# Two 64-row products for the causal triangle, and the place of the normalisation's broadcasts in the queues

### What does this kernel compute?

```python
xn = _layernorm(x, axis=-1)                       # x: 8 x 2048 x 1024, float32
q, k, v = split(xn @ w_in + b_in)                 # 16 heads of 64
scores = q @ k.T / 8 + slope[h] * (kpos - qpos)   # -inf where kpos > qpos
attn = softmax(scores) @ v @ w_out + b_out
ffn = bitlinear(silu(bitlinear(xn, w_gate)) * bitlinear(xn, w_up), w_down)
# bitlinear: rows quantised to 255 levels, weights to -1, 0, 1 times a scale
y = x + attn + ffn
```

### What does the change do?

The triangle is added by two products of 64 rows each, in the same half of the array as the head's scores. Both halves of the partitions hold a copy of the upper 64 rows of the identity, of its lower 64 rows, of the triangle's upper left 64x64 corner, and of the triangle's lower 64 rows. The first product adds the upper keys' part to the first 64 queries (the rest of that part is zero), the second the lower keys' part to all 128. The constant grows from 128 to 448 columns.

In `ORDER` the four events of a half's normalisation are no longer put in by times set when the half ends. `normalize()` walks the halves: `nrec` 6 us (of the order's own estimate) behind the sums, `nbc` at least 4 us behind `nrec` and only once the half is the first one left, that is behind both `nmul` of the half in front, and `nmul` at least 22 us behind the sums and 10 us behind `nbc`.

```diff
+    def normalize(upto=-1):
+        for half in list(norm):
+            i, forced = half["i"], half["i"] <= upto
+            if half["next"] == "nrec" and (forced or now >= half["sums"] + 6.0):
+                order.append(("nrec", i))
+                half.update(next="nbc", rec=now)
+            if half is not norm[0]:
+                continue
+            if half["next"] == "nbc" and (forced or now >= half["rec"] + 4.0):
+                order.append(("nbc", i))
+                half.update(next="nmul", bc=now)
+            if half["next"] == "nmul" and (forced or now >= max(half["sums"] + 22.0, half["bc"] + 10.0)):
+                order.extend([("nmul", i, 0), ("nmul", i, 1)])
+                norm.pop(0)
@@ pv
-                    while norm and norm[0][1][1] <= 2 * s + qh - 2:
-                        order.append(norm.pop(0)[1])
+                    normalize(2 * s + qh - 2)
@@ the loop over steps
-                while norm and norm[0][0] <= now:
-                    order.append(norm.pop(0)[1])
+                normalize()
...
-                first = max(now, norm[-1][0] - 16.0 if norm else 0.0)
-                norm += [(now + 6.0, ("nrec", i)), (now + 6.0, ("nbc", i)),
-                         (first + 26.0, ("nmul", i, 0)), (first + 27.0, ("nmul", i, 1))]
-                norm.sort(key=lambda entry: entry[0])
-    order.extend(ev for _, ev in norm)
+                norm.append(dict(i=i, sums=now, next="nrec"))
+    normalize(14)
@@ make_consts
+    eye, half = np.eye(128).astype(BFNP), lambda a: np.concatenate([a, a])
+    tri = np.concatenate([half(eye[:64]), half(eye[64:]), half(tri[:64, :64]), half(tri[64:])], axis=1)
@@ pe_score
-            ins = e.matmul(self.P[at["bank"]][0:128, m:m + 128], self.ident, self.tri, start=False, stop=True,
-                           skip_group_check=True)
+            tri = self.tri[64 * loc:64 * loc + 64]
+            e.matmul(self.P[at["bank"]][0:128, m:m + 64], tri[:, 0:128], tri[:, 256:320], start=False, stop=True,
+                     tile_position=(64 * loc, 0), skip_group_check=True)
+            ins = e.matmul(self.P[at["bank"]][0:128, m:m + 128], tri[:, 128:256], tri[:, 320:448], start=False, stop=True,
+                           tile_position=(64 * loc, 0), skip_group_check=True)
```

More of the change, by code:

```diff
@@ L241, in make_consts @@
     tri = np.where(np.arange(128)[:, None] <= np.arange(128)[None, :], 0.0, -30000.0).astype(BFNP)
-    return eb, tri, np.eye(128).astype(BFNP)
+    eye, half = np.eye(128).astype(BFNP), lambda a: np.concatenate([a, a])
+    tri = np.concatenate([half(eye[:64]), half(eye[64:]), half(tri[:64, :64]), half(tri[64:])], axis=1)
+    return eb, np.ascontiguousarray(tri), eye
 def n2T_at(s):
@@ L336, in memory @@
         self.ones_row128 = f(o, 128, 1)
-        self.tri = b(o + 256, 128)
         self.ones_row = b(o + 384, 128, 1)
@@ L340, in memory @@
         self.ident = b(o + 1536, 128)
-        A = (o + 1664 + 15) // 16 * 16
+        self.tri = b(o + 1664, 448)
+        A = (o + 2112 + 15) // 16 * 16
         X = A + 16384
```

### Where does the old version spend its time?

How to read it: one execution, slowest core, us unless ns; L and a number is a source line. 1 busy time by engine, 2 the same in 40 slices (tenths; PEclk the granted TensorE clock), 3 DMA queues, 4 the chain that set the end, 5 groups by cost and what they waited for, 6 DMA issues and landing times.

```text
span 1352.1 us, 19198 instructions; the slowest of 8 cores (1336.6 to 1352.1 us)
## 1 busy us (share of the span) xinstructions
PE 1220.1 (90%) x5517; PEld 515.5 (38%) x5560; DVE 788.9 (58%) x1247; ACT 533.9 (39%) x957; POOL 118.2 (9%) x171
## 2 busy tenths in 40 slices
PE   2879988889987887999999999999997999899996
PEld 1333433333332332233444444444443444344442
DVE  6884234657566689522167779999996445622221
ACT  3665998669756665821445311122210111000000
POOL 3111110210111010100000000000001000000000
PEclk9999998979998888899999999999998999999998
DMA  9376995886767456999755636464538346388881
GB/s 189 119 175 150 239 238 145 230 206 212 207 184 221 162 165 189 157 179 231 282 164 165 173 115 162 144 172 123 149 98 202 66 110 136 84 186 187 173 216 47
DMA packets 289477, 228.19 MB, mean 169 GB/s; under 512 B 239840, under 2 KB 242272, under 8 KB 289376
## 3 DMA queue, kind: packets, MB, share of 16 engines
q1 hardware_dynamic: 256176, 176.34, 51.0%
q0 software_dynamic: 30896, 42.23, 14.0%
q10 hardware_dynamic: 2304, 8.39, 1.8%
HBM read 184.72 MB, written 50.46 MB: 174 GB/s over the span
## 4 chain that ended last, share of the span: by engine, by line
PE 71%; DVE 13%; issue 6%; DMA 5%; ACT 2%; SPq 1%; DVEq 1%; POOL 0%; ACTq 0%; POOLq 0%
PE pb L620 30%; PE pb L638 16%; PE pb L696 6%; PE pb L712 6%; PE pb L731 5%; PE pb L599 4%; PE pb L718 2%; DVE ar L1045 2%; DVE ar L1049 1%; DMA s_rec<-ar 1%; DVE ar L917 1%; PE pb L567 1%; DVE ar L925 1%; DVE ar L952 1%; ACT ar L823 1%
## 5 line engine op out<-in xcount | busy, mean ns | idle before, releaser
L620 PE MATMUL pb<-ar 128*128 128x512 fp8e4 x2048 | 446.3, 380 | 2.8 <-DVE ar L967 1.6
L823 ACT ACTIVATE ar<-pb,ar 128x512 bf16<-128x512 f32 (+3 forms) x522 | 269.7, 607 | 118.7 <-PE pb L718 76.7
L620 PEld LDWEIGHTS pb<-ar 128*128 128x128 bf16 x2048 | 200.0, 98 | 247.5 <-issue 9.9
L638 PE MATMUL pb<-ar 128*128 128x512 fp8e4 x1024 | 225.3, 383 | 10.9 <-DMA ar<-s_n 7.0
L798 ACT ACTIVATE ar<-pb,ar 128x512 f32<-128x512 f32 x128 | 88.0, 688 | 364.5 <-PE pb L620 364.5
L712 PE MATMUL pb<-ar 64*128 64x512 bf16 (+3 forms) x502 | 146.2, 355 | 13.5 <-ACT ar L823 8.6
L696 PE MATMUL pb<-ar 128*128 128x512 bf16 x483 | 135.7, 405 | 22.4 <-DVE ar L1068 9.7
L967 DVE SCALAR_TENSOR_TENSOR ar<-pb,ar 128x512 f32<-128x512 f32 x128 | 91.4, 737 | 110.6 <-PE pb L620 110.6
L638 PEld LDWEIGHTS pb<-ar 128*128 128x128 bf16 x1024 | 100.9, 99 | 134.8 <-issue 16.4
L731 PE MATMUL pb<-ar 128*65 128x512 bf16 (+3 forms) x502 | 133.8, 361 | 14.1 <-DVE ar L874 13.6
L810 ACT ACTIVATE ar<-ar 128x1024 f32<-128x1024 f32 x96 | 103.7, 1080 | 0.0
(11 more groups left out here) (87 smaller groups left out, 833.9 us busy)
## 6 DMA issues: line engine op xcount, KB each, us to landing
ar<-w_gate SPq DMA_DIRECT2D x64, 512.0 KB, 5.5
ar<-w_up SPq DMA_DIRECT2D x64, 512.0 KB, 5.1
ar<-w_down SPq DMA_DIRECT2D x64, 512.0 KB, 6.4
ar<-x SPq DMA_DIRECT2D x32, 512.0 KB, 5.4
s_n<-ar POOLq DMA_DIRECT2D x32, 512.0 KB, 4.4
ar<-s_n SPq DMA_DIRECT2D x64, 256.0 KB, 7.5
ar<-s_rec POOLq DMA_DIRECT2D x32, 256.0 KB, 5.5
s_acc<-ar ACTq DMA_DIRECT2D x16, 512.0 KB, 7.3
```

The source lines that it names most:

```text
L620: ins = e.matmul(self.P[g % 6][:], nT[t % 4][:, c // 2, c % 2], codes[:, c // 2, c % 2, 512 * oc:512 * oc + 512], start=(c == 0), stop=(c ...
L638: ins = e.matmul(self.P[6 + half][:], n2T[n2T_at(s)][:, c // 2, c % 2], md[:, c // 2, c % 2, 512 * half:512 * half + 512], start=(c == 0), ...
L823: ins = e.activation(out=self.p_sb[loc][at["ring"]][:, q0 - 512 * j:q1 - 512 * j], in_=self.P[at["bank"]][0:128, q0 - st["wlo"]:q1 - st["w ...
```

### What were the times without the change?

| | |
|---|---|
| median of three runs (lowest, highest) | 1360.22 us (1357.83, 1401.63) |
| the profiled execution | 1353.63 us, span of its slowest core 1352.1 us |
| spans of the eight cores | 1336.6 to 1352.1 us, granted clock 0.956 to 0.963 |
| PE, DVE, ACT, POOL busy | 90%, 58%, 39%, 9% of the span |
| chain that ended last | PE 71%, DVE 13%, issue 6%, DMA 5%, ACT 2% |
| the triangle's products (L718) | 256, median 229 ns, 135.7 to 579.6 us; 2% of the chain |
| `nmul` (L917) | 32, median 1218 ns, 177.5 to 614.2 us; 1% of the chain |

### What was predicted before the run?

The prediction took TensorE's in-order queue to set the pace in attention. From 1360 us it took 10 for the triangle and 4 for the broadcasts, giving 1346 us, 8 times in 10 between 1331 and 1359.

### What happened to the run time?

The edit saved 1.5% of the run time.

| | before | changed |
|---|---|---|
| median | 1359.3 us | 1337.97 us (1334.51 to 1340.45, 4 runs) |
| ratio, 95% interval | 1 | 0.9845 [0.9815, 0.9875] |
| spans of the cores in the profiled execution | 1336.6 to 1352.1 us | 1317.1 to 1338.9 us |

The kernel is faster by 1.55%, 21 us; the prediction said 1346 us, 14 us faster, in a range of 1331 to 1359.

What follows compares the result with a forecast made beforehand.

Steps and rivals of the forecast that it cites:

- the change acts only in attention: Whole kernel: only the attention stage was expected to change, where a typical 100 us has TensorE busy for 82.9 us.
- TensorE's queue sets the pace there: Attention: the in-order queue of TensorE was taken as the bound, busy 82.9 of 100 us, VectorE 68.6, ScalarE 62.1.
- TensorE's saving: Score pairs in attention: 0.15 to 0.2 us less a pair, 19 to 26 us of TensorE's time.
- the price of 0.54 us: Score pairs in attention: the old triangle was said to cost some 0.54 us a pair, 69 us over 128 pairs.
- Half was said to reach the end: Attention: about half of the 19 to 26 us taken off TensorE was to shorten the kernel, about 10 us.
- The broadcasts' 4 us: Normalisation in attention: the new order was to remove about 4 us of waiting caused by VectorE's 9.9 us for a late broadcast.
- The strongest way to the other side: Triangle products: weights not loaded ahead, 0.1 us for each of 256 extra products, 26 us, half showing: 1369 us; no chance given.

### Why was the prediction right, and which of its steps were not?

**The main cause.** The triangle's product over the full array stood between the scores of the two heads, which use one half of the array each. In the trace of before, a pair of 512-column scores with it took 0.86 us of TensorE's queue, and a pair without it 0.32; in the changed kernel, which adds the triangle by products in the same halves as the scores, the pair takes 0.41 us. Over the attention stage TensorE's busy time fell from 386 to 347 us in the median core, the stage from 441.2 to 422.1 us, and the kernel by 21 us, a ratio of 0.9845. With the new triangle alone, in the old order of the normalisation's events, the ratio was 0.9840 [0.9795, 0.9886].

**Direction and size.** The prediction was faster by 14 us, 1346 us, in a range that held the 1338; the kernel gained 21. That the change acts only in attention was right: the output projection behind it takes 69.8 us in both. That TensorE's queue sets the pace there was right in part: it was busy for 386 of 441 us, and the gain came from its work, but attention also got 18 us shorter (433.0 to 415.1, with the old triangle in the new order) when VectorE alone was freed of its waits.

**TensorE's saving was mis-sized.** The prediction took 0.15 to 0.2 us a pair, 19 to 26 us, because "the second head's score still stands behind the first head's three in the queue". In the changed kernel that is so for 184 of the 768 pairs of equal width on the eight cores. In 541 the two scores start together, before the first head's triangle: for the pair in one stretch from 305.09 the triangle's products start at 305.31. What decides between these ways no run shows. A pair of 512-column scores saved 0.45 us, one of 128 columns 0.29 (0.55 to 0.26); only 17 of the 96 pairs of equal width on a core have 512 columns, so the price of 0.54 us, read from one of these and taken for all 128, was too high too. With the triangle left out altogether TensorE's busy time fell by 48.5 us (386.1 to 337.6), and not by 69. In the changed kernel it fell by 39.5 us, or 0.31 for each of 128 pairs. The Trainium skill, "TensorE: Matmul & The Clock Gate", section "The mechanism", says that products at different tile positions of the array run beside each other, a few ns apart; the two scores in one stretch of 0.40 us, each 0.39 long, agree.

**It was the interleaving, not the 128 rows.** With the old 128-row products kept, but both put behind both scores, the pair took 0.45 us and the kernel had a ratio of 0.9860 [0.9825, 0.9895], the same within the intervals. So the two full products cost 0.13 us when they stand together behind the scores, and some 0.54 when they alternate with products in the halves, where the array goes from halves to full, back, and to full again instead of once. That a product must follow one into the same PSUM bank is not what costs: the weights of a projection into another bank also start only 0.32 us behind a pair of scores (385.30 to 385.62). The Trainium skill, "TensorEngine Tiling (Array Packing)", section "Key Properties", says that a change of the tiling mode drains TensorE; the 0.31 us from a score to the full product of before, where a product in the other half can start within the same hundredth, agrees.

**Half was said to reach the end; it was less.** The prediction let half of TensorE's saving reach the end. In the old order 40 us of its busy time became 15 us of the stage (441.2 to 426.2), 0.37. With too small a saving times too large a share, the two errors worked against each other: 10 us was forecast for the triangle, and with it alone the kernel gained 22. The rest went into new waits: TensorE waited 60 us for VectorE where it was 43, and 16 for ScalarE where it was 9. With the triangle left out altogether TensorE was busy 8 us less again, at a granted clock of 0.903 for 0.915, and the kernel was not faster (0.9851). So neither factor of this term had its measured size, and it is the width of the range that held the 1338.

**The broadcasts' 4 us did not come on top.** 4 us were forecast from the new order of the normalisation's events, as VectorE's one wait of 9.9 us for a broadcast would go. That wait did not go, it grew: VectorE waited for broadcasts 16.6 us in the median core (9.6 before) and 25.9 in the slowest. The wait for the sums fell by more, from 27.1 us with the triangle alone (37.2 less 10.1) to 16.6 in the changed kernel (33.2 less 16.6), and the median core's attention was 4.1 us shorter than with the triangle alone. But the longest core was 2.2 us longer, and that one sets the time; over all executions compared, the longest core took 1333.0 to 1338.9 us with the whole change, and 1335.1 and 1339.5 with the triangle alone. The new order alone, with the old triangle, gave a ratio of 0.9902 [0.9864, 0.9939]; together with the new triangle nothing can be measured beyond the triangle's own gain. The two parts do not add. Why the order alone gives that much is only partly shown: of its 8.2 us of the stage, 5.8 are a shorter busy time of TensorE for the same products, at a granted clock of 0.925 for 0.911, and 3.2 a shorter wait for VectorE (medians, which need not add up).

**What holds the changed kernel.** With VectorE made independent of the normalisation's transfers, all transfers still made, the stage fell from 422.1 to 398.6 us and the kernel to a ratio of 0.9611 [0.9577, 0.9644]. VectorE evacuates the projections in the same queue in which it waits for the sums and the broadcasts, 33 us in all, and TensorE stands behind it. The same removal took 17.9 us off the stage of the kernel with the old triangle, so this was no hidden price of the change alone, but in the new order the triangle was worth 16.5 us of the stage without these waits and 10.9 with them: a third of what it could give was lost there. In the old order, with its waits, it was worth 15.0, so most of that loss came with the new order. That leaves 18 of the 34.6 us that TensorE saved in those two kernels: waits for VectorE (27.6 to 38.8) and for ScalarE (9.7 to 16.2), which no run took apart further.

**The strongest way to the other side**, three dependent products whose weights aren't loaded ahead, did not come: before the weights of the triangle's second product TensorE's weight loads show 0.9 us of idle time in all, five times, and none before those of the first; the second product starts 0.03 us behind the first (305.31, 305.34).

### What carries over to other kernels?

Where products of two halves of the array are to run beside each other, keep every full-array product from between them: either give it the halves' shape, or put it behind both. Read the price from the distances between starts, not from busy times: 0.54 us for a pair of 512-column scores here, for two products of 0.23 us each. Read it at every width that occurs: at 128 columns it was 0.39. And when a saving on the bounding engine is multiplied by the share that reaches the end, look in its neighbour's in-order queue for waits on transfers whose length doesn't shrink with it: here they were worth 23.5 us of the stage, more than the change (19.1).

### What did the runs show of the hardware?

**The queue of TensorE.** A score in the other half of the array started before two products that stand ahead of it in the program: in the pair at 305.09 both scores start within 0.02 us, and the first head's triangle 0.22 us behind them (305.31). In 584 of 768 pairs the second score started before the first head's triangle.

**A stall costs TensorE twice.** The changed kernel's core 5 ahead of, in and behind the stall of 8.35 us (PE busy, PEld, DVE, ACT, POOL, granted clock, DMA share, GB/s):
```profile
360.00:371.00 11.00, 8.49 (x52) 3.71 (x52) 4.35 (x7) 7.97 (x16) 2.62 (x4) 1.00 0.95 245
371.00:379.80 8.80, 0.48 (x8) 0.17 (x6) 5.49 (x7) 1.25 (x4) 1.06 (x1) 0.75 0.24 69
379.80:386.00 6.20, 6.17 (x16) 1.89 (x17) 0.98 (x2) 1.72 (x3) 1.04 (x2) 0.52 0.94 270
386.00:394.00 8.00, 8.00 (x58) 3.80 (x58) 6.76 (x10) 6.84 (x14) 0.00 (x0) 1.00 0.66 190
```
Before the stall the clock was at 2.4 GHz. TensorE stood still, and when it took up again it was at 1.2 GHz for most of the next 6 us: four projection products took 1.86 us (379.83), where four later ones took 1.04:
```profile
388.05 1.04 PE L710 MATMUL pb<-ar 128*128 128x512 bf16 x4
```
Over the whole stage, when VectorE's waits for the transfers were gone, the granted clock rose from 0.911 to 0.944, and TensorE's busy time fell by 6.4 us (346.6 to 340.2) for the same products.
